# Two hidden tiles of each MLP issued ahead of the layer's last four output projections

**Profiler page.** How to read it: one execution, slowest core, us unless ns; L and a number is a source line. 1 busy time by engine, 2 the same in 40 slices (tenths; PEclk the granted TensorE clock), 3 DMA queues, 4 the chain that set the end, 5 groups by cost and what they waited for, 6 DMA issues and landing times.

```text
span 2398.6 us, 33731 instructions; the slowest of 8 cores (2385.3 to 2398.6 us)
## 1 busy us (share of the span) xinstructions
PE 2111.0 (88%) x10384; PEld 858.7 (36%) x10384; DVE 1165.9 (49%) x1791; ACT 1111.7 (46%) x1308; POOL 667.9 (28%) x550
## 2 busy tenths in 40 slices
PE   5899899889889778776899999997777689999998
PEld 2322222222223233333344444443333344444443
DVE  4565665556646567776522221115677642222355
ACT  1288778888766426666211211224666531211100
POOL 3232333334424366221020002216432001000353
PEclk9899999999989889998999999999999899999999
DMA  8100002300012231224273212423022437221243
GB/s 212 40 1 10 10 1 45 62 10 1 27 44 106 79 118 41 97 86 125 99 131 61 36 27 78 142 97 115 14 84 91 136 110 127 38 45 18 101 172 123
DMA packets 51642, 177.70 MB, mean 74 GB/s; under 512 B 6672, under 2 KB 7056, under 8 KB 49040
## 3 DMA queue, kind: packets, MB, share of 16 engines
q1 hardware_dynamic: 36352, 124.15, 14.5%
q0 software_dynamic: 15120, 51.39, 12.4%
HBM read 184.95 MB, written 41.95 MB: 95 GB/s over the span
## 4 chain that ended last, share of the span: by engine, by line
PE 69%; DVE 13%; issue 9%; ACT 4%; DMA 3%; POOL 2%; DVEq 1%; ACTq 0%; POOLq 0%; SPq 0%
PE PS L1190 25%; PE PS L1205 13%; PE PS L1074 7%; PE PS L1016 5%; PE PS L1119 4%; PE PS L1158 3%; PE PS L1109 2%; PE PS L1154 2%; PE PS L1130 2%; DMA ARENA<-x 2%; PE PS L1086 2%; DVE ARENA L1259 1%; PE PS L1164 1%; ACT ARENA L1470 1%; DVE ARENA L1375 1%
## 5 line engine op out<-in xcount | busy, mean ns | idle before, releaser
L1470 ACT ACTIVATE ARENA<-PS,gbias 128x1024 bf16<-128x1024 f32 x512 | 552.0, 1115 | 135.8 <-PE PS L1017 131.2
L1190 PE MATMUL PS<-ARENA 128*128 128x512 bf16 x2816 | 613.6, 381 | 0.0
L1190 PEld LDWEIGHTS PS<-ARENA 128*128 128x128 bf16 x2816 | 276.3, 98 | 333.5 <-issue 5.3
L1294 DVE SCALAR_TENSOR_TENSOR ARENA<-PS,b_s,ARENA 128x512 bf16<-128x512 f32 x176 | 132.1, 751 | 456.7 <-ACT ARENA L1539 455.4
L1539 ACT ACTIVATE ARENA<-PS,b_s 128x512 f32<-128x512 f32 x176 | 120.8, 687 | 464.1 <-PE PS L1190 464.0
L1074 PE MATMUL PS<-ARENA 128*128 128x512 bf16 x1024 | 313.4, 394 | 10.8 <-ACT ARENA L1470 9.9
L1205 PE MATMUL PS<-ARENA 128*128 128x512 bf16 x1408 | 306.5, 379 | 4.2 <-DVE ARENA L1294 4.2
L1016 PE MATMUL PS<-ARENA 64*128 64x512 bf16 x512 | 202.3, 396 | 31.3 <-ACT ARENA L1470 28.9
L1017 PE MATMUL PS<-ARENA 64*128 64x512 bf16 x512 | 203.5, 398 | 0.0
L1205 PEld LDWEIGHTS PS<-ARENA 128*128 128x128 bf16 x1408 | 137.0, 98 | 167.6 <-issue 5.2
L915 POOL DMA_DIRECT2D ARENA<-l_w x36 | 19.0, 528 | 603.2 <-PE PS L1190 603.2
(11 more groups left out here) (120 smaller groups left out, 2575.8 us busy)
## 6 DMA issues: line engine op xcount, KB each, us to landing
ARENA<-spill_x SPq DMA_DIRECT2D x80, 512.0 KB, 4.1
spill_x<-ARENA SPq DMA_DIRECT2D x64, 512.0 KB, 2.7
ARENA<-l_w POOLq DMA_DIRECT2D x44, 512.0 KB, 5.1
ARENA<-x SPq DMA_DIRECT2D x32, 512.0 KB, 5.3
ARENA<-l_w POOLq DMA_DIRECT2D x44, 256.0 KB, 7.7
ARENA<-xpos SPq DMA_DIRECT2D x8, 1024.0 KB, 7.3
ARENA<-spill_x SPq DMA_DIRECT2D x32, 256.0 KB, 2.8
out<-ARENA SPq DMA_DIRECT2D x16, 512.0 KB, 2.7
```

Source lines behind the costliest of these rows:

```text
L1190: k = e.matmul(bank(2 * p + ag), m.W1[cc % 4][:, c * 256 + ag * 128:c * 256 + ag * 128 + 128], m.XW[b][:, c, :], start=c == 0, stop=c == 7)
L1294: e.scalar_tensor_tensor(m.H2[b][cc], bank(2 * mlp_pair(i)[0]), b1c[:, cc:cc + 1], m.GL[j % 3], ALU.add, ALU.mult).then_inc(s.V_h2, 1)
L1470: e.activation(exps(u), bank(2 * (u % 2), 2), AF.Exp, bias=gbias[a % 2][:, b:b + 1], scale=GSCALE).then_inc(s.S_exp, 1)
```

**Old kernel.**

| What | Before |
|---|---|
| Time, median of 3 runs (lowest to highest) | 2401.31 us (2397.94 to 2415.35) |
| The profiled execution's own time | 2400.16 us |
| Its span (slowest of 8 cores; all 2385.3 to 2398.6) | 2398.6 us |
| TensorE (PE) busy | 2111.0 us, 88% |
| VectorE (DVE) busy | 1165.9 us, 49% |
| ScalarE (ACT) busy | 1111.7 us, 46% |
| GpSimd (POOL) busy | 667.9 us, 28% |
| Chain that ended last, by engine | PE 69%, DVE 13%, issue 9%, ACT 4%, DMA 3% |
| Hidden MLP matmuls (L1190) | 613.6 us, 2816 of them |
| MLP multiplications on DVE (L1294) | 132.1 us, 751 ns each |

**Reference program.**

```python
def _layer(x, wqkv, qs, ksc, wo, lg, lb, w1, b1, w2, b2):      # x: 2048 x 1024 on each core
    q, k, v = split(shift_token(x) @ wqkv)                     # 8 heads of 64
    o = local_attention(rotary(q), rotary(k), v)               # windows of 512, and the one before
    x = x + o @ wo
    h = shift_token(x)                                         # second half of the columns: one token later
    h = layernorm(h) * lg + lb
    a, g = split(h @ w1 + b1)                                  # 2 x 2730 columns, padded to 2 x 2816
    x = x + (a * gelu(g)) @ w2 + b2
    return x
for l in range(2): x = _layer(x, ...)
```

**Change tried.** The first two MLP tiles, (0, 0) and (0, 1), are taken out of the group of nine and put into the plan ahead of the `o` jobs of tiles 12 to 15; the other seven stay behind those jobs. Both layers do this. TensorE's wait for the copy out of the attention's last values is kept for the tile in banks 4 and 5 alone, VectorE's wait for the transposes of tile 11 goes, and the Gelu buffers are counted from the start of each layer's MLP.

```diff
@@ class Plan, layer()
         while self.queue or self.open or self.pend:
             self.step(8)
 
+        first = [(cc, b) for cc in range(3) for b in range(3)]
+        for cc, b in first[:2]:
+            self.step(mlp=(l, cc, b))
         for t in range(12, 16):
             for h in range(2):
                 self.push("o", l, t, h)
         while self.queue or self.open:
             self.step(8)
-        first = [(cc, b) for cc in range(3) for b in range(3)]
-        for cc, b in first:
+        for cc, b in first[2:]:
             self.step(mlp=(l, cc, b))
             if any(ready <= self.now() for ready, _ in self.queue):
                 self.step(8)
@@ tensor_hidden
             if i < 3:
                 e.wait_ge(s.S_exp, layer_u1[l])
-                e.wait_ge(s.V_oe, lchunk[(l, NW - 1, LP - 1)] + 1)
+                if p == 2:
+                    e.wait_ge(s.V_oe, lchunk[(l, NW - 1, LP - 1)] + 1)
@@ vector_program
-                    if i == 0:
-
-                        job_done(e, "h", l, 11, 0)
-                    e.scalar_tensor_tensor(m.H2[b][cc], bank(2 * mlp_pair(i)[0]), b1c[:, cc:cc + 1], m.GL[j % 3],
+                    e.scalar_tensor_tensor(m.H2[b][cc], bank(2 * mlp_pair(i)[0]), b1c[:, cc:cc + 1], m.GL[i % 3],
@@ scalar_program
-                    e.activation(m.GL[j % 3], bank(2 * mlp_pair(i)[0] + 1), AF.Gelu,
+                    e.activation(m.GL[i % 3], bank(2 * mlp_pair(i)[0] + 1), AF.Gelu,
```

**After the run.** The edit hardly moved the run time (-0.41%).

The changed kernel takes 2390.69 us (median of 17 runs) against 2400.39 us for the kernel before (17 runs): the ratio is 0.9959, with a 95% interval of 0.9945 to 0.9973.

What follows compares the result with a forecast made beforehand. The prediction saw TensorE waiting at each layer's attention end (6.88, 7.25 us) and behind the projections (5.53 us). Moved tiles bring 7.07 less about 0.5 us, twice: 13 us from 2401.3 gives 2388 us, range 2380 to 2398 us.

Steps and rivals of the forecast that it cites:

- the two tiles are done while TensorE would wait: End of each layer's attention: two hidden tiles, 7.07 us of matmuls, fill TensorE's first wait of 6.88 and 7.25 us.
- The second wait isn't uncovered: Behind the output projections, where TensorE waits 5.53 us: two tiles still stand between projections and the first transposes.
- The moved pair ends some 2 us past the old wait: First wait: the clock is low after idling, one tile takes 5.80 us, so the pair ends some 2 us late.
- VectorE does two products first: Ahead of adding the projections, VectorE does two products of 0.75 us for the moved tiles.
- has caught up by tile 14: LayerNorm of tile 11 leaves the projections for the first moved tile's step, so VectorE should have caught up by tile 14.
- LayerNorm 12 no longer stands behind tile 14's read-back: Tile 11's transposes come earlier, pushing tile 13's projections a step; LayerNorm 13 then stands behind tile 15's read-back instead.
- the wait moves by one tile and keeps its size: Behind the projections: TensorE's second wait, 5.53 us before, moves by one tile and keeps about its size.
- 0.5 us a layer is lost: Each layer: about 0.5 us is taken off the two tiles' 7.07 us, leaving 6.5 us.
- the term: The second wait's move by one tile at about its size, LayerNorm 13 standing behind tile 15's read-back.
- the 13 us of the forecast: Both layers: 7.07 less about 0.5 us, 6.5 us a layer, twice, taken from 2401.3 us.

**Why the prediction came out right, and where its sum did not.**

The main cause of the 9.7 us (2400.39 to 2390.69) is the one forecast: the two tiles are done while TensorE would wait, which brought 6.3 us of it. Call *stretch* what lies between the transposes of tile 10 and those of tile 15, where the change acts. The rest of the first MLP product behind it fell from 289.35 to 282.45 us in each layer, 6.90 us, which is the two tiles; the stretch grew from 48.0 to 51.4 us in layer 0 and from 47.6 to 51.7 us in layer 1 (means of the cores). That leaves 3.5 and 2.8 us. Filling the same wait with 32 spare matmuls, and moving no tile, left the time at 1.0009 of before (0.9982 to 1.0035), though it shortened the stretches by 0.8 and 2.1 us. So it is the work that counts in the main, not that TensorE is kept busy.

Point by point:

- *The second wait isn't uncovered, as two tiles still stand between projections and transposes.* Right: two tiles still follow the projections.
- *The moved pair ends some 2 us past the old wait, and VectorE does two products first, but has caught up by tile 14.* This held for the projections and failed for what follows them. The first projection came 0.9 and 1.2 us later on the mean, and the last ended 21.5 and 21.3 us after tile 10's transposes, against 21.5 and 21.9 us. But VectorE now does the moved tiles' products ahead of tile 12's residual sum, and before them, on the traced core, the LayerNorm of tile 11, which had stood behind that sum. So tile 12's row goes to DRAM 13.8 us after tile 10's transposes in both layers, against 12.4 us before (means of the cores). Timeline of all engines, core 1 of the kernel before, where those transposes start at 1129.18 (L1429 is the residual sum, L766 the store), then core 7 of the changed kernel, where they start at 1128.80 (L1296 the products, L1431 the sum, L768 the store):

```profile
1139.15 0.69 DVE L1429 TENSOR_TENSOR ARENA<-PS,ARENA 128x512 f32<-128x512 f32 x1 [2.29 <-PE PS L1164]
...
1141.63 0.32 SPq L766 DMA_DIRECT2D spill_x<-ARENA  x1
```

```profile
1139.11 1.40 DVE L1296 SCALAR_TENSOR_TENSOR ARENA<-PS,b_s,ARENA 128x512 bf16<-128x512 f32 x2
1140.43 0.68 DVE L1431 TENSOR_TENSOR ARENA<-PS,ARENA 128x512 f32<-128x512 f32 x1
...
1142.57 0.32 SPq L768 DMA_DIRECT2D spill_x<-ARENA  x1
```

  In the program each read-back waits for its store to land, and SyncE issues the next store behind it, so the delay isn't made up: tile 13's read-back landed 1.7 and 2.6 us later after tile 10's transposes than before, tile 14's 1.8 and 2.5 us. With the change in layer 0 alone, tile 12's row left at 13.78 us in that layer and at 12.45 us in the other; with the 32 spare matmuls, which bring no product, at 11.9 and 11.4 us.
- *LayerNorm 12 no longer stands behind tile 14's read-back, but LayerNorm 13 stands behind tile 15's; the wait moves by one tile and keeps its size, so 0.5 us a layer is lost.* The order is right, and the wait at tile 13's transposes did keep its size, 5.6 and 5.4 us against 5.75 and 4.76 us at tile 12's before. The step that failed is that nothing would stay at tile 12's: 2.5 and 3.3 us stayed there (means of the cores), as LayerNorm 12 now stands behind tile 13's statistics, whose read-back had become later. So 3.4 and 4.1 us were given back and not 0.5.
- *What the term also left out* is that LayerNorm 13 stands on VectorE not only behind tile 15's read-back but behind the product of the fourth MLP tile. Its Gelu stands on ScalarE behind the root of tile 14's variance, and each switch between the two functions loads a table; VectorE waited 4.13 us for that Gelu. On that core tile 15's read-back had landed 1.9 us before its statistics began, right behind the product, and on the mean 1.5 and 1.6 us before (0.1 to 2.3). So this chain accounts for no more than that of the wait at tile 13's transposes; the rest is the read-back. In the traced stretch the changed kernel has seven table loads where the kernel before had three, of 1.28 us each. The Trainium skill's page "ScalarE: Activation LUTs" (What ACT_TABLE_LOAD costs) gives about 1283 ns for one, and the trace agrees; the drain of about 1380 ns that it adds to each isn't seen here, where the next activation starts 0.02 us behind the load (1163.76 + 1.28, then 1165.06).

That the place of tile 11's transposes, which sets this order, costs most of what was given back was shown from both sides. Put ahead of tile 13's projections in the kernel before, with no tile moved, they lengthened the stretches by 3.1 and 3.6 us and made the kernel slower (1.0041, 1.0024 to 1.0057); there, though, TensorE also waited 3.66 us at those transposes, about twice as long as in the changed kernel. Put back behind tile 14's projections in the changed kernel, they gave 2.0 to 2.1 and 2.8 to 3.1 us of stretch back, with 0.9945 (0.9930 to 0.9961) against 0.9960 (0.9947 to 0.9972) beside it, intervals that overlap. The 1.1 to 1.4 us a layer that were still lost then fit the later store of tile 12, which left at 13.8 us there too, but no run took that delay away by itself.

So the two stretches give 6.3 us and not the 13 us of the forecast. That the time came within 3 us of the forecast 2388 us is luck, for it had help from a gain that the sum didn't have: the attention of layer 1, up to its stretch, took 270.0 and, in a second profile, 268.9 us, against 273.6 us before. Without these 3.6 us it would have been some 2394 us. TensorE runs the same instructions there in the same order, and what differs in the rows is the clock, in two places. The first is right at the start. The first waits of layer 1 are followed by 24 projections of its queries and keys; timeline of PE, core 7 of the kernel before, where the granted clock was 0.76 over these matmuls:

```profile
1627.71 0.61 PE L1145 MATMUL PS<-ident_s,ARENA 128*128 128x128 bf16 x8 [2.28 <-ACT ARENA L1548]
1628.26 7.03 PE L1158 MATMUL PS<-ARENA 128*128 128x512 bf16 x24
```

and core 1 of the changed kernel, where it was 1.00:

```profile
1619.19 0.61 PE L1147 MATMUL PS<-ident_s,ARENA 128*128 128x128 bf16 x8 [2.29 <-ACT ARENA L1550]
1619.74 5.34 PE L1160 MATMUL PS<-ARENA 128*128 128x512 bf16 x24
```

The wait ahead is the same, 2.28 and 2.29 us, and the 24 matmuls take 7.03 or 5.34 us. Seven of the eight cores spent about 42 us up to the first attention values before, and three of eight did after, the rest about 40: 41.8 us on the mean before, 40.5 us after. That is 1.2 us of the 3.6. It isn't what sets the kernels apart: with the spare matmuls, and with tile 11's transposes early and no tile moved, the start took 40.8 and 40.5 us, and the attention of layer 1 still 273.0 and 273.3 us.

The second place is some 200 us further on. From 195 to 222 us behind the last matmul of layer 0's MLP the granted clock was 0.92 on the mean of the cores in the kernel before and 0.95 in the changed one. Over all profiles it was 0.84 to 0.92 in the three with no tile moved in layer 0 and 0.95 to 0.99 in the five with. Timeline of PE, core 0 of the kernel before, then the same four matmuls on core 1 of the changed kernel (granted clock around them 0.53, near the lower of its two levels, and 1.00, the upper one):

```profile
1819.29 1.91 PE L1154 MATMUL PS<-ARENA 128*128 128x512 bf16 x4
```

```profile
1816.02 1.03 PE L1156 MATMUL PS<-ARENA 128*128 128x512 bf16 x4
```

Why the clock falls there in one kernel and not in the other stays open: the gain came with every profile that had the moved tiles in layer 0 (268.9 to 271.2 us) and with none that had not (273.0 to 273.6 us), but no run isolates what carries over.

**What to carry to other kernels.**

A wait is filled for good only by work that was on the path elsewhere: look for tiles whose inputs are ready early, move them in, and check that the latency chain behind still has as much cover as before. In a statically ordered plan, inserting steps also moves everything that is timed by step counts; one group of transposes that came one slot earlier cost 2.0 to 3.1 us of the 6.9 us that the two tiles brought in each layer. What the moved work does on the other engines moves with it: two products of 0.75 us and a LayerNorm stood ahead of the first store here, and the serial chain of stores and read-backs began 1.4 us later. So compare the order of all engines before and after, and follow each in-order engine through what now stands ahead of the critical item, including what it waits for in turn.

**What the runs showed of the hardware that was not expected.**

The same 24 matmuls behind the same 2.28 us wait ran in 7.03 us on one core and in 5.34 us on another (granted clock 0.76 and 1.00), and in the kernel before both times occur on cores of one execution. A stage that the change didn't touch differed by 3.6 us between kernels (273.6 and 270.0 us), about as much as each layer's own gain. A stage's length in one kernel is therefore no firm base for small sums in another.
